# A two-layer decoder on one core: norms centred by TensorE, gate products taken a step later by ScalarE, box angles folded before they are moved

**Trace summary.** The page is one execution under the profiler, slowest core; times in us unless marked ns, Lnnn a source line. Parts: engine busy times, 40 slices in busy tenths (PEclk is TensorE's granted clock), DMA queues, the critical chain, the costliest instruction groups (busy, mean ns, idle before and its releaser), DMA issues.

```text
span 362.5 us, 8272 instructions
## 1 busy us (share of the span) xinstructions
PE 305.4 (84%) x3406; PEld 178.5 (49%) x3406; DVE 282.2 (78%) x425; ACT 214.8 (59%) x363; POOL 83.7 (23%) x81
## 2 busy tenths in 40 slices
PE   5186989887899989999999898957779899999882
PEld 1032323222333467778877675422224577777761
DVE  2979999888899649879986845698842778998776
ACT  2939786868998534655457465578742445565431
POOL 4001656454667000001900000000001524222000
PEclk9776999999999999999999999995596999999997
DMA  5595000003567591000000000000000022210001
GB/s 168 192 276 239 1 1 0 2 0 66 90 147 158 99 294 77 5 0 4 2 2 2 2 4 0 3 0 0 0 0 0 2 40 33 36 21 4 4 2 58
DMA packets 31492, 18.41 MB, mean 51 GB/s; under 512 B 26464, under 2 KB 28768, under 8 KB 30816
## 3 DMA queue, kind: packets, MB, share of 16 engines
q1 hardware_dynamic: 31456, 17.89, 18.9%
HBM read 11.59 MB, written 5.24 MB: 46 GB/s over the span
## 4 chain that ended last, share of the span: by engine, by line
PE 55%; DVE 21%; ACT 13%; issue 6%; DMA 1%; SPq 1%; POOL 1%; DVEq 0%; ACTq 0%; POOLq 0%
PE psum L475 50%; PE psum L862 3%; PE psum L669 2%; ACT arena_b L1257 2%; ACT arena_a L1103 2%; ACT arena_b L1075 1%; ACT arena_b L1095 1%; DVE arena_a L1620 1%; ACT arena_a L1064 1%; DVE arena_a L1605 1%; DVE small L1610 1%; DVE arena_a L1612 1%; DVE small L1618 1%; ACT arena_b L1210 1%; DVE arena_b L1761 1%
## 5 line engine op out<-in xcount | busy, mean ns | idle before, releaser
L1360 POOL TENSOR_TENSOR arena_a<-arena_a,arena_b 128x1024 f32<-128x1024 f32 x15 | 31.8, 2120 | 45.9 <-DVE arena_b L1509 45.9
L475 PE MATMUL psum<-arena_b 64*64 64x9 f32 (+2 forms) x804 | 38.3, 289 | 1.9 <-ACT arena_b L1230 0.8
L1521 DVE TENSOR_TENSOR_SCAN arena_a<-arena_b,psum 128x512 f32<-128x512 f32 x32 | 37.3, 1205 | 0.3
L1803 DVE TENSOR_REDUCE small<-psum 128x16 f32<-128x1024 f32 x16 | 19.6, 1224 | 13.0 <-PE psum L475 12.5
L475 PEld LDWEIGHTS psum<-arena_b 64*64 64x64 f32 (+2 forms) x804 | 19.3, 138 | 17.9 <-issue 16.4
L475 PE MATMUL psum<-xc,logg 128*128 128x512 f32 x32 | 20.2, 718 | 8.3 <-DVE sq L1495 7.7
L1257 ACT ACTIVATE arena_b<-psum 128x512 f32<-128x512 f32 x32 | 17.5, 595 | 15.4 <-PE psum L862 15.4
L475 PE MATMUL psum<-arena_a 64*64 64x64 f32 (+1 forms) x576 | 25.2, 265 | 0.5 <-DVE arena_a L1640 0.5
L475 PEld LDWEIGHTS psum<-arena_a 64*64 64x64 f32 (+1 forms) x576 | 13.7, 140 | 15.8 <-issue 13.6
L475 PE MATMUL psum<-xw,const 128*128 128x512 f32 x24 | 17.8, 857 | 3.4 <-DVE small L1714 3.4
L1516 DVE SCALAR_TENSOR_TENSOR arena_b<-psum,par,arena_b 128x1024 f32<-128x1024 f32 x16 | 20.4, 1276 | 0.2
(11 more groups left out here) (238 smaller groups left out, 703.1 us busy)
## 6 DMA issues: line engine op xcount, KB each, us to landing
g_scratch<-arena_a SPq DMA_DIRECT2D x64, 64.0 KB, 2.6
logg<-g_scratch SPq DMA_DIRECT2D x4, 1024.0 KB, 6.1
logg<-in_rkvo SPq DMA_DIRECT2D x8, 256.0 KB, 4.4
xw<-in_xw SPq DMA_DIRECT2D x1, 2048.0 KB, 8.6
logg<-arena_a SPq DMA_DIRECT2D x8, 128.0 KB, 2.4
ffn_w<-in_ffn SPq DMA_DIRECT2D x1, 576.0 KB, 9.5
x<-in_xT SPq DMA_DIRECT2D x2, 256.0 KB, 3.5
arena_a<-in_ctxT SPq DMA_DIRECT2D x1, 512.0 KB, 4.3
```

Source lines behind the costliest of these rows:

```text
L475: return nc.tensor.matmul(o, l, r, start=start, stop=stop, **kw)
L1360: g.tensor_tensor(two, two, pairs[n % 3][:, :, HALF + 1:], ALU.add).then_inc(s.ab_done, 1)
L1521: return v_.tensor_tensor_scan(sums[n % 3][:, i * HALF:(i + 1) * HALF], pairs[n % 3][:, i, 0:HALF], scan_mask, 0.0, ALU.add, ALU.mult)
L1803: v_.tensor_reduce(mx.rearrange("p (r h) -> p r h", r=4), s4, axis=AX.X, op=ALU.max).then_inc(s.a_max, 1)
```

**Old kernel.**

| | us |
|---|---|
| median of 3 runs | 364.59 |
| the profiled execution, its own time | 364.24 |
| its span, first to last instruction | 362.5 |
| PE busy | 305.4 (84%) |
| DVE busy | 282.2 (78%) |
| ACT busy | 214.8 (59%) |
| POOL busy | 83.7 (23%) |

**Reference program.**

```
x = x + L0_attn(ln(x))                         # RWKV: gates, running sums over 64 tokens, 1024 channels
x = x + L0_xattn(ln(x), ctx, ctx, boxes)       # 16 heads; a bias from the boxes, below
x = x + L0_ffn(ln(x))                          # 4-bit weights, 16-bit activations, scales from a global max
x = x + L1_attn(ln(x))                         # 16 heads of 8
x = x + L1_xattn(ln(x), ctx, ctx)
x = x + L1_ffn(ln(x))                          # int8

ln(x)  = (x - mean(x)) / sqrt(var(x) + eps)
pos    = log(clip(|centre_n - centre_m| / size_n)), log(size_n / size_m)      # four numbers for each pair of boxes
g      = relu(concat(sin(100 pos), cos(100 pos)) @ Wg + bg)                   # per head and pair
mn     = softmax(log(clip(g, 1e-6)) + q k / 8)
```

**Modification.** Norms: a matrix `centre` (identity minus 1/128) is made by VectorE at the start; TensorE multiplies x by it and so writes x minus its mean into PSUM; ScalarE squares that and VectorE scales it from there. The subtraction L1430 goes in the four norms concerned (three of layer 0, the first of layer 1; the second norm of layer 1, done tile by tile, keeps its own), with other banks and, in three norms, another order around them. In the RWKV loop ScalarE takes the gate product of the step before, between `r_er` and `r_e`, and the logarithms begin a step later. The angles are folded in the two tiles before they are moved. Behind the norm of the feed-forward block and in it the spreads and the unread products stand elsewhere.

```diff
-LOG_STEPS = 6
+LOG_STEPS = 7
...
+        def centre_bank(n, h):
+            return half(pC if n == 3 and h else pA, 1 if n == 3 else h)
         def var_bank(n, h):
-            if n == 2:
-                return half(pC if h else pA, h)
-            return half(pC if n == 4 else pB, h)
+            return half(pC if n == 2 and h else pB, 1 if n == 2 else h)
...
             def box_moved(k, t):
+                sp.wait_ge(s.box_cl, 2 - k)
...
-            def ln_mean(n, h):
-                mm(half(pA, h), mean_w, half(x, h)).then_inc(s.ln_mean, 1)
+            def ln_centre(n, h):
+                mm(centre_bank(n, h), centre, half(x, h)).then_inc(s.ln_xc, 1)
...
-            pe.wait_ge(s.const_in, 16)
+            pe.wait_ge(s.centre_set, 1)
...
             def x_q(j):
                 if j == 0:
-                    pe.wait_ge(s.ln_xc, 4)
                     pe.wait_ge(s.ln_done, 3)
-                elif j >= 2:
+                elif j == 1:
+                    pe.wait_ge(s.ln_ln, 4)
+                else:
                     pe.wait_ge(s.s_scaled, j - 1)
...
-                    last = mm((pD if j == 1 else pA)[:, 256 * i:256 * i + 256], wq[:, cc * P:(cc + 1) * P],
+                    last = mm((pD if j == 0 else pB if j == 1 else pA)[:, 256 * i:256 * i + 256], wq[:, cc * P:(cc + 1) * P],
...
             def x_scores(t):
...
                 if t >= 1:
                     pe.wait_ge(s.s_scaled, t)
+                else:
+                    pe.wait_ge(s.ln_done, 4)
...
             x_q(0)
+            ln_var(1, 1)
             x_k(1)
             x_q(1)
-            ln_var(1, 1)
             x_scores(0)
...
-            context_keys(0)
             x_wo(TILES - 1)
-            pe.wait_ge(s.r_q, 1)
-            nc.tensor.transpose(pD[:, 512:576].bitcast(BF16), r8T[:], ident16[:]).then_inc(s.r_qs, 1)
-            pe.wait_ge(s.r_dg, 1)
-            mm(pD[:, 640:768], mean_w, r_diag).then_inc(s.r_row_p, 1)
             pe.wait_ge(s.x2_done, TILES)
             pe.wait_ge(s.w_done, 1)
-            ln_mean(2, 1)
+            ln_centre(2, 1)
+            pe.wait_ge(s.r_q, 1)
+            nc.tensor.transpose(pB[:, P:P + 64].bitcast(BF16), r8T[:], ident16[:]).then_inc(s.r_qs, 1)
+            pe.wait_ge(s.r_dg, 1)
+            mm(pB[:, 2 * P:3 * P], mean_w, r_diag).then_inc(s.r_row_p, 1)
+            ln_var(2, 1)
+            context_keys(0)
             context_keys(1)
-            ln_var(2, 1)
+            pe.wait_ge(s.r_row_s, 1)
             context_values()
...
-            keep_running(1)
+            pe.wait_ge(s.kv_done, 1)
             spread_max(0)
...
+            keep_running(2)
             spread_max(2)
+            keep_running(2)
             pe.wait_ge(s.f_rec, 3)
             keep_running(1)
             spread_max(3)
+            keep_running(1)
             pe.wait_ge(s.f_rec, 4)
+            keep_running(5)
+            spread_max(4)
             keep_running(2)
-            spread_max(4)
-            keep_running(1)
             pe.wait_ge(s.up_q, 2)
...
             ln_var(3, 1)
-            pe.wait_ge(s.ln_done, 7)
+            keep_running(1)
...
             pe.wait_ge(s.ln_ln, 8)
             project(0)
-            keep_running(2)
-            pe.wait_ge(s.ln_xc, 8)
+            keep_running(1)
+            pe.wait_ge(s.ln_done, 8)
             scores(0)
...
             def ln_square(n, h):
                 act.wait_ge(s.ln_xc, 2 * n + h + 1)
-                nc.scalar.activation(half(sq, h), half(xc, h), ACT.Square).then_inc(s.ln_sq, 1)
+                nc.scalar.activation(half(sq, h), centre_bank(n, h), ACT.Square).then_inc(s.ln_sq, 1)
...
                 r_er(n)
+                if 2 <= n <= GATES + 1:
+                    box_relu(n - 2)
                 if n + 2 < RWKV_STEPS:
                     r_e(n + 2)
                 r_er1(n)
-                if n <= GATES:
-                    box_relu(n - 1)
...
-            keys_kept(0)
-            ln_square(2, 1)
-            keys_kept(1)
-            ln_rstd(2, 1)
+            ln_square(2, 1)
+            ln_rstd(2, 1)
+            keys_kept(0)
+            keys_kept(1)
...
-            def ln_centre(n, h):
-                dve.wait_ge(s.ln_mean, 2 * n + h + 1)
-                v_.tensor_tensor(half(xc, h), half(x, h), half(pA, h), ALU.subtract).then_inc(s.ln_xc, 1)
...
+            dve.wait_ge(s.const_in, 16)
+            v_.tensor_tensor(centre, ident, mean_w, ALU.subtract).then_inc(s.centre_set, 1)
...
-            for h in range(2):
-                f, k = box_half(angle, h), box_half(turns, h)
-                dve.wait_ge(s.box_in[h], 4 * 16)
+            for f, k, ready in ((box_wh, box_half(turns, 0), s.box_wh), (box_xy, box_half(turns, 1), s.box_mv)):
+                dve.wait_ge(ready, 1)
                 link(v_.tensor_scalar(k, f, 100.0 / (2 * math.pi), None, ALU.mult))
...
                              cols(p("xbq")[:, 4:8], 2 * P), ALU.add).then_inc(s.q_done, 1)
+            ln_scale(1, 1)
             x_centred(0)
             x_keys(2)
-            ln_scale(1, 1)
...
             x_residual(TILES - 1)
-            dve.wait_ge(s.x2_done, TILES)
-            ln_centre(2, 1)
             ln_scale(2, 0)
-            last_weights(1)
-            ln_scale(2, 1)
...
-            for h in range(2):
-                dve.wait_ge(s.ln_done, 5 + h)
-                last = amax(half(xn, h), 1 + h)
-            link(last)
+            dve.wait_ge(s.ln_done, 5)
+            amax(half(xn, 0), 1)
+            last_weights(1)
+            ln_scale(2, 1)
+            dve.wait_ge(s.ln_done, 6)
+            link(amax(half(xn, 1), 2))
```

More of the change, by code:

```diff
@@ L641, in _ @@
             pe.wait_ge(s.x1_done, 2)
-            ln_mean(1, 1)
+            ln_centre(1, 1)
             x_k(0, range(2, 4))
@@ L1136, in x_queries @@
                     cc = 4 * (j % 2) + i
-                    last = nc.scalar.activation(q_x[j // 2 % 2][:, cc, :], pA[:, 256 * i:256 * i + 256], ACT.Identity,
+                    last = nc.scalar.activation(q_x[j // 2 % 2][:, cc, :], source[:, 256 * i:256 * i + 256], ACT.Identity,
                                                 bias=p("xbq", cc))
@@ L1391, in _ @@
             g.memset(v1_ctx.rearrange("p t b c d -> p (t b c) d")[:, :, 8:9], 1.0).then_inc(s.a_ones, 1)
-            g.tensor_tensor(centre, ident, mean_w, ALU.subtract).then_inc(s.a_ones, 1)
             def keys_by_head(n):
```

60 lines of the change are left out of this document (20 added, 40 removed).

**Outcome.** New time over old: 0.9661, so faster.

The changed kernel takes 352.47 us (median of 4 runs, 351.56 to 353.22) against 364.57 beside it: ratio 0.9661, 95% interval 0.9632 to 0.969. Its profiled execution took 352.62, its span 350.8; before it was 364.24 and 362.5.

What follows compares the result with a forecast made beforehand. No engine bounds the whole; in the RWKV loop a closed loop of ScalarE and TensorE sets the period. Terms sum to -12.9: 364.24 becomes 351.3, or 351.7 us for a median; own range 349.3 to 353.8, wider range 348.8 to 357.0.

Steps and rivals of the forecast that it cites:

- The loop: RWKV loop, steps 3 to 10: moving the gate product removes VectorE's eight waits, leaving VectorE next at 5.38 a step; -7.0 us.
- the end: End of the RWKV loop: the eighth logarithm now runs in step 14, ahead of an instruction that had waited; +0.3 us.
- TensorE's margin: RWKV loop: TensorE needs 5.28 us a step, 0.1 under VectorE's 5.38, so VectorE should set the period.
- a rival of 0.12: RWKV loop: TensorE or ScalarE takes VectorE's place, period near 5.65, half of the 7.0 left, 355.2 us; chance 0.12.
- The start: Before the loop: making `centre` costs 0.4, the earlier fold gains only until VectorE's clip needs `r_e`; -0.35 us.
- The entry: Entry of cross-attention: scores(0) waits for VectorE's scaling, second variance comes earlier, transposes recover 0.31; a loss of +0.95 us.
- The first rival: Feed-forward block on: TensorE falls to 1.2 GHz under the unread products, the 5.7 gain becomes about nothing, 357.5 us; chance 0.17.
- The norm of the feed-forward block: That norm: subtraction goes, context keys leave the projection's way, TensorE is next and puts the first spread at 225.0; -1.3 us.
- the block with the first norm of layer 1: Feed-forward block and layer 1's first norm: thirteen unread products keep TensorE at 2.4 GHz, one subtraction per half goes; -5.7 us.
- project(0) to first maximum: Start of layer 1: one unread product instead of two (2.1), project and scores at full clock (0.7 and 0.4); -3.2 us.
- Squares from PSUM: Norms: ScalarE's squares take longer reading PSUM (685 ns) than SBUF (629), three or four on the chains; +0.2 us.
- the three bounds: Added as independent for the range: start -1.4 to +0.4, cross-attention's entry -0.2 to +1.3, feed-forward norm -0.7 to -1.9 us.

Runs made afterwards that it cites:

- start: The changed kernel with the three unread products of the loop's first step issued without waiting for the first sines; 349.82 us, ratio 0.9606.
- gate_only: The kernel before with only the gate product moved to the middle of ScalarE's step, one step later, logarithms from step 7; 355.22 us, ratio 0.9741.
- keys_first: The changed kernel with the third keys of cross-attention ahead of scores(0) on TensorE instead of behind it; 350.63 us, ratio 0.9631.
- gate_back: The changed kernel with each gate product back at the end of ScalarE's step and logarithms from step 6 again; 359.90 us, ratio 0.9862.
- l1_back: The changed kernel with two unread products between project(0) and scores(0) and none ahead of project(0), as before; 353.72 us, ratio 0.9736.

**Why the prediction was right, and where it was not.**

**The loop (-7.0 and +0.3; measured -7.68): right in mechanism, a little small.** The wait went, VectorE is next, TensorE close behind it. The period came out at 5.27 and not 5.38, because the clip, once it does not wait, starts 0.08 before the instruction ahead of it ends and takes 0.67 instead of 0.70. So the seven steps from the third divisor save 7.53 (44.43 less 36.90), where their waits in the trace before were 6.79. The four steps behind them save 0.28, and the end costs 0.13 of the forecast 0.3. TensorE's margin, which carried a rival of 0.12, held.

**The start (-0.35; measured +0.02): the step that failed is TensorE's three unread products.** The prediction took their 3.41 from before. They now begin after a longer wait and take 4.54, since TensorE works ahead of them earlier and still waits for the same sines; start shows that this wait alone is worth 0.8 to 0.9. `centre` took 1.15, outside its bounds of 0 and 0.69 and not the 0.4 taken. That the variances ended 0.44 late (11.15 against 10.71), near the 0.4, is luck: the products in this execution ran faster (3.78 for 3.95, then the variances 2.27 for 2.96), and gate_only, with the old start, shows such a difference too (3.78 and 2.74). What the start costs or gains in the mean, one execution of each cannot say.

**The entry (+0.95; measured +2.53): the step that failed is TensorE's work from scores(0) to scores(1), taken at full clock.** Up to scores(0) the loss is 1.29 (forecast 1.25), and from scores(1) to the transposes 0.39 is won (forecast 0.31): the term was right for the order, and where the clock holds the entry is +0.90 (25.54 - 24.64). The 1.63 more lie from scores(0) to scores(1). The prediction counted scores(0)'s wait as lateness, and then that "TensorE works without a gap from there to scores(1)". So it does, but behind 2.01 of idling the next eight passes took 3.3 to 3.7 instead of 2.0 in five of the eight profiled executions that have this wait. In the four kernels where the wait is 0.28 or 1.32 they did not. That the wait is the cause rests on keys_first alone: the other three of the four have the early unread products, with which the clock held behind a wait of 2.01 too. The first rival (the lower clock) was right about the danger; the place was behind a wait that the new order made elsewhere. Under the unread products it came in gate_back alone, six in 6.99 instead of 5.67 with the last spread right behind them, and its stretch to the first maximum took 47.88 against 47.80.

**The norm of the feed-forward block (-1.3; measured -1.21)** and **the block with the first norm of layer 1 (-5.7; measured -5.59): right; inside the second, two parts miss by 0.2 to 0.3 and cancel.** First to last spread -0.31 (forecast -0.6), the last products -0.60 and -0.22 (-0.6 together), the norm from second residual to project(0) -1.32 (-1.3), project(0) to first maximum -3.14 (-3.2). But the cause of the last was put on the unread products more than on the clock (2.1 of the 3.2); l1_back shows that the second product is worth 0.17 at full clock. What kept the clock there stays open.

**Squares from PSUM (+0.2): wrong in sign.** Scalar-engine squares (L1002) and logarithms (L1006), whole run, columns as in the earlier trace rows:

```profile
L1002 ACT ACTIVATE sq<-psum 128x512 f32<-128x512 f32 x8 | 4.7, 592 | 11.7 <-PE psum L475 11.7
L1006 ACT ACTIVATE sq<-psum,eps 128x512 f32<-128x512 f32 x8 | 5.5, 687 | 6.3 <-PE psum L475 6.3
```

A square takes 592 ns from PSUM against 629 from SBUF. So the 685 belongs to the logarithm, which reads PSUM in both kernels, and not to PSUM: the prediction compared two functions. The Trainium skill ("VectorE: DVE Perf Modes", Specifications) puts ScalarE closer to PSUM; here the trace agrees, where the prediction said that it did not.

Sum of the misses: +0.37 start, -0.98 loop, +1.58 entry, +0.09 and +0.11 behind it, -0.2 squares, +0.23 at the end: 1.2 over the forecast of -12.9, inside its own range. That it is not more is partly luck, since the loop and the entry missed with opposite signs. The stated range does not follow from the three bounds that it names: around 351.7 they give 350.0 to 352.7 as independent errors and 348.9 to 353.4 added up. 352.47 lies in both.

**What to carry to other kernels.**

A step whose engines all wait a little for each other is a closed loop: find the one instruction that takes its operand the moment it is made, take it a step later, and the sum of the waits can go, down to the next full engine (here eight waits of 7.0 us together; the stretch behind the first of them got 7.7 shorter). When an order is changed, count not only who is late but which gaps TensorE gets by it, because a gap of 2 us can cost as much again behind it. Unread products can hold the clock where they fill a gap (spreads of 0.49 instead of 0.80); made to wait for something late, they become the delay. And a total that comes out as expected shows little by itself: compare stretch by stretch, since the start and the clock differed between executions of the same code by as much as some of the effects.

**What the runs showed of the hardware that was not expected.**

The same wait of 2.0 us of TensorE was followed by the lower clock in five profiled executions (eight passes in 3.26 to 3.68) and not in three (1.99). All five had the late unread products in the loop's first step and the opened loop, two of the three had the early ones, the third the closed loop; why that should matter some 90 us later stays open. A subtraction of 128x128 on VectorE, its first work on the constants just landed, took 1.15 to 1.16 in all twelve traces that have it, more than the 0.69 of one four times as wide; why is not shown.
